# Attention kernel: the turned values of a half are copied out by the scalar engine and divided on GpSimd

### What is the reference?

```python
attn1 = jnp.einsum('bthd,bshd->bhts', q1, k1) * scale
attn2 = jnp.einsum('bthd,bshd->bhts', q2, k2) * scale
score = jax.nn.softmax(attn1 - lam * attn2, axis=-1)
out = jnp.einsum('bhts,bshd->bthd', score, v)
out = (1.0 - LAMBDA_INIT) * out.reshape(B, T, E)
return out @ W_proj
```

### What was edited?

A third step is put into the `out` unit. The vector engine makes only the reciprocals, from PSUM. The scalar engine then copies the turned tile from PSUM to SBUF (`ob`), after the four exponentials of the step in its order, and waits for the reciprocals first. GpSimd multiplies `ob` with the reciprocals into `AO`. TensorE waits for the copy (`ob_rd`) before it uses the PSUM buffer again. The semaphores of the stage are cleared at the head of the next stage.

```diff
             @block.gpsimd
...
+                for v in range(HALVES):
+                    g, t = v // NB, v % NB
+                    b, h0, t0 = g // (d.NG // d.B), g % (d.NG // d.B) * G, t * d.TPC
+                    pool.wait_ge(ob_rd, v + 1)
+                    pool.wait_ge(m_rd, place("out", v))
+                    o = ob[:, t, :].rearrange("p (j h e) -> p j h e", h=G, e=32)
+                    r = rs[:, t, :].rearrange("p (j h) -> p j h", h=G)
+                    dst = AO[:, b * NS + t0:b * NS + t0 + d.TPC, h0 * HD:(h0 + G) * HD]
+                    nc.gpsimd.tensor_tensor(dst.rearrange("p j (h e) -> p j h e", e=HD), o[:, :, :, 0:HD],
+                                            r.unsqueeze(3).to_broadcast([P, d.TPC, G, HD]),
+                                            ALU.mult).then_inc(ao_ok, 1)
             @block.tensor
...
                     if n >= 2:
                         pe.wait_ge(m_rd, n - 1)
+                        if items[n - 2][0] == "out":
+                            pe.wait_ge(ob_rd, items[n - 2][1] + 1)
             @block.scalar
...
                         nc.scalar.activation(osb[:, t % NB, :], ps_o[:], ACT.Copy).then_inc(o_rd, 1)
+                    for kind, v, _ in side[u]:
+                        if kind == "out":
+                            n = items.index((kind, v, 0))
+                            act.wait_ge(m_ps, n + 1)
+                            act.wait_ge(m_rd, n + 1)
+                            if v >= NB:
+                                act.wait_ge(ao_ok, v - NB + 1)
+                            nc.scalar.activation(ob[:, v % NB, :], ps_m[:, n % 2, 0, :], ACT.Copy).then_inc(ob_rd, 1)
             @block.vector
...
                     else:
-                        g, t = v // NB, v % NB
-                        b, h0, t0 = g // (d.NG // d.B), g % (d.NG // d.B) * G, t * d.TPC
+                        if v >= NB:
+                            dve.wait_ge(ao_ok, v - NB + 1)
                         o = ps_m[:, n % 2, 0, :].rearrange("p (j h e) -> p j h e", h=G, e=32)
-                        r = rs[:, t, :].rearrange("p (j h) -> p j h", h=G)
-                        link(nc.vector.reciprocal(r, o[:, :, :, HD]))
-                        dst = AO[:, b * NS + t0:b * NS + t0 + d.TPC, h0 * HD:(h0 + G) * HD]
-                        nc.vector.tensor_tensor(dst.rearrange("p j (h e) -> p j h e", e=HD), o[:, :, :, 0:HD],
-                                                r.unsqueeze(3).to_broadcast([P, d.TPC, G, HD]),
-                                                ALU.mult).then_inc(m_rd, 1)
+                        nc.vector.reciprocal(rs[:, v % NB, :].rearrange("p (j h) -> p j h", h=G), o[:, :, :, HD])\
+                            .then_inc(m_rd, 1)
...
             def _(sp):
+                sp.sem_clear(keep["used"])
```

More of the change, by code:

```diff
@@ L447, in stage_attention @@
         rs = st.sb("rs", [P, NB, d.TPC * G])
+        ob = st.sb("ob", [P, NB, d.CH])
+        ob_rd, ao_ok = st.sem("ob_rd"), st.sem("ao_ok")
         BANKS = 3
@@ L682, in _ @@
                     else:
-                        g, t = v // NB, v % NB
-                        b, h0, t0 = g // (d.NG // d.B), g % (d.NG // d.B) * G, t * d.TPC
+                        if v >= NB:
+                            dve.wait_ge(ao_ok, v - NB + 1)
                         o = ps_m[:, n % 2, 0, :].rearrange("p (j h e) -> p j h e", h=G, e=32)
-                        r = rs[:, t, :].rearrange("p (j h) -> p j h", h=G)
-                        link(nc.vector.reciprocal(r, o[:, :, :, HD]))
-                        dst = AO[:, b * NS + t0:b * NS + t0 + d.TPC, h0 * HD:(h0 + G) * HD]
-                        nc.vector.tensor_tensor(dst.rearrange("p j (h e) -> p j h e", e=HD), o[:, :, :, 0:HD],
-                                                r.unsqueeze(3).to_broadcast([P, d.TPC, G, HD]),
-                                                ALU.mult).then_inc(m_rd, 1)
+                        nc.vector.reciprocal(rs[:, v % NB, :].rearrange("p (j h) -> p j h", h=G), o[:, :, :, HD])\
+                            .then_inc(m_rd, 1)
+        assert max(st.sems) - min(st.sems) + 1 == len(st.sems)
+        keep["used"] = range(min(st.sems), max(st.sems) + 1)
 def stage_mlp(nc, d, io, keep):
```

### What does the profiler show before the change?

One profiled execution on the slowest core, in us unless ns is written; L12 is line 12 of the kernel. 1 busy time (PEld: TensorE's weight loads), 2 busy tenths in 40 slices (PEclk: granted clock), 3 DMA queues, 4 the chain that ended last, 5 costly groups with the idle time before them and its releaser, 6 DMA issues. The chain is left out here.

```text
span 1243.3 us, 18349 instructions
## 1 busy us (share of the span) xinstructions
PE 1090.3 (88%) x7006; PEld 754.3 (61%) x7006; DVE 908.9 (73%) x1699; ACT 629.1 (51%) x1098; POOL 217.8 (18%) x172
## 2 busy tenths in 40 slices
PE   2969999999999878777868569999997899999998
PEld 2823333333333347656757457888886789889986
DVE  7778999999999424689888576555553788897833
ACT  2526878788787852876631133333333433433324
POOL 6004400000000001000033204000000744654400
PEclk9969999999999989998988769999999899999979
DMA  2871133033120010000000111101100100000010
GB/s 93 201 240 31 23 53 52 3 52 52 24 31 3 1 39 1 1 1 1 1 1 1 34 56 34 30 22 35 35 1 15 45 1 1 2 1 1 2 64 6
DMA packets 24850, 40.02 MB, mean 32 GB/s; under 512 B 3116, under 2 KB 12344, under 8 KB 24760
## 3 DMA queue, kind: packets, MB, share of 16 engines
q1 hardware_dynamic: 24760, 38.82, 13.0%
HBM read 28.06 MB, written 10.49 MB: 31 GB/s over the span
## 5 line engine op out<-in xcount | busy, mean ns | idle before, releaser
L667 DVE TENSOR_REDUCE att_mx<-att_ps_m 128x2 f32<-128x1024 f32 x256 | 311.0, 1225 | 23.8 <-PE att_ps_m L561 20.2
L650 ACT ACTIVATE att_prob<-att_ps_s 128x512 f32<-128x512 f32 x512 | 278.2, 596 | 79.3 <-PE att_ps_s L589 66.6
L605 PE MATMUL att_ps_o<-att_prob,v_rows 128*32 128x256 f32 (+1 forms) x1920 | 159.4, 405 | 0.0
L1767 POOL TENSOR_TENSOR qry_prod<-qry_qr,lin_ksum 128x512 f32<-128x512 f32 x64 | 93.8, 1466 | 306.5 <-ACT qry_qr L1888 306.5
L589 PE MATMUL att_ps_s<-qst,kst 50*128 50x512 f32 x512 | 128.1, 496 | 13.6 <-ACT att_prob L650 12.6
L589 PEld LDWEIGHTS att_ps_s<-qst,kst 50*128 50x128 f32 x512 | 48.2, 183 | 126.9 <-ACT att_prob L650 117.2
L561 PE MATMUL att_ps_m<-kst,qst 48*128 48x512 f32 x512 | 110.0, 424 | 9.0 <-DVE att_mx L667 7.2
L1888 ACT ACTIVATE qry_qr<-qry_ps_q 128x512 f32<-128x512 f32 x64 | 38.3, 598 | 131.0 <-PE qry_ps_q L152 114.6
L1468 DVE SCALAR_TENSOR_TENSOR key_k_lo<-key_ps_k,key_k_hi 128x512 fp32r<-128x512 f32 x64 | 44.2, 690 | 67.8 <-ACT key_k_hi L1548 67.3
L605 PEld LDWEIGHTS att_ps_o<-att_prob,v_rows 128*32 128x32 f32 x1920 | 38.2, 108 | 84.5 <-ACT att_prob L650 71.4
L1068 ACT ACTIVATE mlp_junk<-mlp_z,mlp_nlev 128x1024 bf16<-128x1024 f32 x64 | 72.7, 1139 | 23.0 <-DVE mlp_nlev L904 21.5
(11 more groups left out here) (364 smaller groups left out, 2448.2 us busy)
## 6 DMA issues: line engine op xcount, KB each, us to landing
qst<-qk_parts SPq DMA_DIRECT2D x48, 128.0 KB, 4.3
kst<-qk_parts SPq DMA_DIRECT2D x48, 128.0 KB, 6.8
qk_parts<-att_out SPq DMA_DIRECT2D x16, 256.0 KB, 5.5
qk_parts<-qk_lo SPq DMA_DIRECT2D x16, 256.0 KB, 5.7
residual<-L_attn_x SPq DMA_DIRECT2D x4, 512.0 KB, 6.0
lin_wq_raw<-L_attn_Wk SPq DMA_DIRECT2D x4, 512.0 KB, 3.6
lin_wq_raw<-L_attn_Wv SPq DMA_DIRECT2D x4, 512.0 KB, 3.6
lin_wq_raw<-L_attn_Wq SPq DMA_DIRECT2D x4, 512.0 KB, 5.8
```

The lines of the kernel that those rows point to most:

```text
L605: ins = nc.tensor.matmul(ps_o[32 * h:32 * h + 32, cols], vall[:, NS * b + s, h0 + h, :], prob[:, u % PR, h, cols], start=s == 0, stop=s == ...
L650: nc.scalar.activation(prob[:, u % PR, 2 * j + r, :], ps_s[:, (n + r) % BANKS, :], ACT.Exp).then_inc(exp_ok, 1)
L667: nc.vector.reduce_max(mx[:, v % 2, :, m], ps_m[:, n % 2], AX.X).then_inc(m_rd, 1)
L1767: nc.gpsimd.tensor_tensor(prod[:, u % 2, :], qr[:, u % 2, :], ksum[:, b, cols(n)], ALU.mult).then_inc(pr_ok, 1)
```

### How fast was the old version?

| what | value |
|---|---|
| median of 3 runs | 1247.23 us (1247.14 to 1247.43) |
| the profiled execution | 1245.16 us |
| its span in the profile | 1243.3 us |
| matmuls on TensorE (PE), busy | 1090.3 us |
| vector engine (DVE), busy | 908.9 us |
| scalar engine (ACT), busy | 629.1 us |
| GpSimd (POOL), busy | 217.8 us |
| DVE row maxima L667 | 256 times, mean 1225 ns, 311.0 us |
| ACT exponentials L650 | 512 times, mean 596 ns, 278.2 us |

### Did it help?

Run time went up by 0.53%.

The changed kernel takes 1253.9 us (median of 4 runs, 1252.0 to 1253.96) against 1247.18 us for the kernel before (1245.55 to 1247.43): the ratio is 1.0053, 95% interval 1.0038 to 1.0068, so it is about 0.5% slower. The profiled execution took 1252.0 us, its span is 1250.1 us.

What follows compares the result with a forecast made beforehand. The prediction took a slackless TensorE and scalar-engine loop of scores and exponentials to bound the attention. Its terms, 5.9 + 0.5 + 1.1 = 7.5 us slower than 1247.18 us, gave 1254.7 us, range 1250.0 to 1259.0.

Steps and rivals of the forecast that it cites:

- three terms of the sum: Attention: 5.9 us for 14 halves, about 0.5 us for the second last half, 1.1 us behind the last; 7.5 us slower.
- the relief of the vector engine: Out unit: 0.42 us less per half starts the next row maximum at most a few hundredths earlier, as it awaits matmuls.
- the forecast's strongest case for a faster kernel: Attention: vector engine is the true pacer; 15 x 0.42 us gained, 1.1 us lost, about 1242 us; chance of faster 0.08.
- the copy can't use the scalar engine's wait: Out unit: the 0.60 us copy waits for reciprocals ending at 289.67, so it can't use the 1.63 us idle gap.
- What a half pays: Out unit: copy ends near 290.33 after a 0.06 us handover, so exponentials and everything behind them start 0.42 us later.
- How many halves pay: Attention loop: 14 halves pay 0.42 us each, 5.9 us; the second last, with no maxima beside it, about 0.5 us.
- The end: Behind the last half: copy 0.60, GpSimd product 0.81 and handover 0.1 replace a 0.42 us product, 1.1 us more.

### Why the prediction held, and where it missed

The forecast was 7.5 us slower, 1254.7 us; measured were 6.7 us, 1253.9 us. The direction and the mechanism held, three terms of the sum were too large, and one part of the loss was not in it.

**The main cause.** Each half of the attention pays about 0.3 us because the scalar engine's copy stands behind the vector engine's reciprocals and ahead of the next exponentials, in a loop of scores and exponentials that has no slack. A half, measured from one copy of finished values (`osb`) to the next, takes 22.28 us instead of 21.99 us, which over 13 halves is 3.8 us. Without the copy, but with the product gone from the vector engine, a half takes 21.97 us and the kernel what it took before (ratio 1.0005, 0.9989 to 1.0022). With the product back on the vector engine and a copy of the same size in the same place (from SBUF, 0.63 us against 0.60 us from PSUM), a half takes 22.29 us. With the copy ahead of the reciprocals, which then read it from SBUF, a half takes 21.97 us with all the work of the change in it. TensorE's granted clock is 1.00 over these halves in every trace.

**That the relief of the vector engine is worth nothing: held.** The forecast was that the next row maximum waits for its matmuls anyway, so that the 0.42 us freed could bring it forward by no more than hundredths. They became a wait of 0.42 us at that very place. The vector engine was the busier of the two in the attention (39.74 us of 42.20 us in the kernel before from 177.8 to 220 us, the scalar engine 33.97 us), yet 0.42 us off it did not shorten a half; the forecast's strongest case for a faster kernel, 1242 us, rested on the vector engine setting the pace. Its reason was put too widely, though: that a maximum starts when its matmuls end is true of the first one behind the turning of a finished half, while there the next three follow one right behind the other (four in 4.97 us).

**That the copy can't use the scalar engine's wait, since it waits for the reciprocals: held in 13 halves.** Turning the two steps round, the copy first and the reciprocals from the copy, hid it fully there.

**What a half pays: too large.** Forecast were 0.42 us, measured about 0.31 us (22.28 against 21.97 us in nearly all of them). The step took the copy's end as the moment at which the exponentials can start. They start 0.49 us behind its start, though it lasts 0.60 us: two instructions of the scalar engine overlap. The Trainium skill states this in "ScalarE: Activation LUTs", under "What ACT_TABLE_LOAD costs": "Back-to-back ACTIVATEs overlap by ≈ 93 ns"; the trace comes near it with 0.60 - 0.49 = 0.11 us. The handover from the reciprocals to the copy, put at 0.06 us without a row for it, took 0.09 us. So the exponentials start 0.34 us later, of which a half pays about 0.31 us.

**How many halves pay: one too many, and the second last cost less.** Forecast were 14 halves with maxima and 0.5 us for the out unit with none beside it. Thirteen paid. From one copy of finished values to the next, the interval with the 14th out unit took 21.40 us against 21.43 us before, and the one with the 15th 16.99 us against 16.80 us. The forecast read one out unit and took thirteen others to be like it. In the 14th TensorE's products with the values stand between the turned tile and the next scores, which end 0.99 us behind the tile and not 0.44 us, so the copy (424.75 to 425.35) lies in the wait for them. In the 15th it starts 0.18 us ahead of the scores' end and puts the exponentials off by 0.19 us. So the loop grew by 3.9 us in this trace (328.05 against 324.11), not by 5.9 + 0.5 = 6.4 us.

**The end: nearly right.** For the three steps behind the last half in place of two, 1.1 us were forecast, measured 3.40 - 2.45 = 0.95 us. The GpSimd product took 0.62 us, less than the 0.81 us taken for it. That was the mean of twelve additions, not products, of equal size, of which one took 1.71 us; their median is 0.72 us. The handovers, put at 0.1 us without a row for them, came to 0.15 us (0.95 - 0.60 - 0.62 + 0.42).

**What was not forecast.** 3.94 + 0.95 = 4.9 us of the measured 6.7 us are in the trace of the attention. A second trace of the changed kernel shows 6.4 us there (332.94 against 326.56 from the first copy of values to the next stage), and most of the difference is the last interval: 18.24 us instead of 16.99 us, with TensorE's clock at 1.2 GHz for 3 us of it. Of the executions in the traces the three others with a copy took 16.99, 18.32 and 18.31 us there, the three without one 16.79 to 16.81 us; in the two of over 18 us the granted clock fell as well (means of 0.72 and 0.68 over the first 4.1 to 4.5 us). That the first profiled execution took 1252.0 us and the other three of that kernel 1253.9 us would fit a fall of the clock in those three, but they left no trace. Whether the copy brings the fall about is open: the kernel with the copy ahead of the reciprocals shows it too, and one execution of the changed kernel does not. All three traces with the fall come from one chip, and none of a kernel without the copy is known to come from it, so the chip may matter as well. In the first trace, which has no fall, the rest lies behind the attention (792.3 us against 790.4 us), where the kernel before, with nothing but a delay added, took 792.95 us, so nothing shows that this part belongs to the change. So the closeness of forecast and measurement is partly luck: terms 2.6 us too large stood against 1.8 us that were not forecast.

The copy was not tried beside the reciprocals, nor beside a product that reads the same PSUM tile. By the Trainium skill, "PSUM — Partial Sum Buffer", under "PSUM bank collisions raise a hardware error", two engines must not read one bank on the same partitions at once, so one of them has to come first; no run here shows it.

### What carries over to other kernels?

Before moving work off a busy engine, look at what the instruction behind it waits for: if that is another engine at nearly the same moment, the time becomes a wait. A receiving engine's idle time only takes the work if the work can start inside it, so look at what releases it: here the copy started 0.35 us behind the reciprocals' start and cost 0.3 us a half, and cost nothing when it came first, nor in the one half in which the scores came later. One unit read in a trace does not stand for all: the 14th and the 15th out unit stood otherwise and cost nothing and 0.19 us. At the end of the stage the longer chain over three engines was paid in full (0.95 us for one multiplication moved).

### What did the runs show of the hardware?

- The granted clock fell to 1.2 GHz at the start of the last half in one execution of the changed kernel and stayed at 2.4 GHz in another, behind the same wait of TensorE of 0.97 us; that moved the last interval by 1.25 us (18.24 against 16.99).
- A copy of 128x512 on the scalar engine took 0.60 us from PSUM and 0.63 us from SBUF, and in both cases held the next instruction back by 0.49 to 0.54 us.
- A GpSimd product of 128x256 with a broadcast operand took 0.62 us, an addition of plain tiles of that size 0.72 us in the median of twelve (0.81 us in the mean, one took 1.71 us); the vector engine's product, from PSUM, 0.42 us.
